# First token tile's projection and norms beside the last pair of heads, sums of weights through TensorE, eight more block buffers, two projection banks

**Profiler page.** One profiled execution on the slowest core, in us unless ns is written; L12 is line 12 of the kernel. 1 busy time (PEld: TensorE's weight loads), 2 busy tenths in 40 slices (PEclk: granted clock), 3 DMA queues, 4 the chain that ended last, 5 costly groups with the idle time before them and its releaser, 6 DMA issues.

```text
span 1445.7 us, 24022 instructions; the slowest of 8 cores (1415.7 to 1445.7 us)
## 1 busy us (share of the span) xinstructions
PE 1241.0 (86%) x8064; PEld 499.7 (35%) x8064; DVE 816.6 (56%) x1137; ACT 588.1 (41%) x738; POOL 244.1 (17%) x385
## 2 busy tenths in 40 slices
PE   1889989998999998005799999999999999999984
PEld 0443323232233322002344444444444444444431
DVE  3674635354666688813566556665566556665531
ACT  1224868787688788001312332133222332133220
POOL 4230011010111211001102220222112220222002
PEclk9999999999999999557899999999999999999997
DMA  9659998898777888770155546555655647455554
GB/s 207 178 176 203 245 211 259 175 263 156 196 197 207 220 252 259 249 232 23 37 134 136 139 124 178 126 134 146 146 153 132 139 131 175 131 125 148 130 146 116
DMA packets 203687, 243.34 MB, mean 168 GB/s; under 512 B 92960, under 2 KB 167200, under 8 KB 203568
## 3 DMA queue, kind: packets, MB, share of 16 engines
q1 hardware_dynamic: 198624, 228.90, 60.0%
q0 software_dynamic: 4944, 12.90, 5.3%
HBM read 212.58 MB, written 16.91 MB: 159 GB/s over the span
## 4 chain that ended last, share of the span: by engine, by line
PE 40%; DMA 28%; DVE 16%; issue 7%; ACT 6%; POOL 1%; SPq 1%; DVEq 1%; POOLq 0%; ACTq 0%
PE ps_g L608 12%; PE ps_u L611 11%; PE ps_dn L623 11%; DMA chunk<-wuT 8%; DMA chunk<-wgT 8%; DMA chunk<-wdT 7%; DVE stage L713 3%; ACT gu_i L971 3%; DVE wacc L686 3%; PE ps_pj L596 2%; PE ps_v L506 2%; DMA x_sb<-x 2%; DVE wg_sb L713 1%; ACT g_act L965 1%; DMA b_bc<-lnb_row 1%
## 5 line engine op out<-in xcount | busy, mean ns | idle before, releaser
L928 ACT ACTIVATE p_sb<-ps_s 128x1024 bf16<-128x1024 f32 (+1 forms) x320 | 280.0, 900 | 62.6 <-PE ps_s L556 50.7
L608 PE MATMUL ps_g<-wg_sb,xq_fm 128*128 128x512 fp8e4 x1024 | 245.3, 383 | 32.2 <-DMA xq_fm<-xq_tm 30.4
L623 PE MATMUL ps_dn<-wd_sb,gq_fm 128*128 128x512 fp8e4 x1024 | 238.0, 381 | 15.1 <-ACT ob L977 12.4
L611 PE MATMUL ps_u<-wu_sb,xq_fm 128*128 128x512 fp8e4 x1024 | 243.7, 381 | 0.0
L808 DVE TENSOR_TENSOR gu<-g_act,ps_u 128x512 f32<-128x512 bf16 x128 | 87.5, 684 | 242.6 <-ACT g_act L965 242.6
L965 ACT ACTIVATE g_act<-ps_g,rsg 128x512 bf16<-128x512 f32 x128 | 87.0, 681 | 315.2 <-PE ps_u L611 315.2
L686 DVE TENSOR_REDUCE wacc<-chunk 128x1 f32<-128x1024 f32 x96 | 116.4, 1218 | 99.7 <-DMA chunk<-wdT 45.1
L608 PEld LDWEIGHTS ps_g<-wg_sb,xq_fm 128*128 128x128 bf16 x1024 | 100.5, 98 | 156.2 <-issue 38.7
L623 PEld LDWEIGHTS ps_dn<-wd_sb,gq_fm 128*128 128x128 bf16 x1024 | 100.3, 98 | 138.2 <-issue 19.6
L611 PEld LDWEIGHTS ps_u<-wu_sb,xq_fm 128*128 128x128 bf16 x1024 | 100.8, 98 | 122.7 <-issue 3.4
L551 PE MATMUL ps_s<-oT,k_sb 64*64 64x512 bf16 (+3 forms) x1280 | 122.9, 371 | 13.7 <-issue 8.1
(11 more groups left out here) (88 smaller groups left out, 1107.7 us busy)
## 6 DMA issues: line engine op xcount, KB each, us to landing
wd_sb<-wd_q SPq DMA_DIRECT2D x128, 512.0 KB, 3.9
chunk<-wgT SPq DMA_DIRECT2D x64, 512.0 KB, 5.9
chunk<-wuT SPq DMA_DIRECT2D x64, 512.0 KB, 6.0
chunk<-wdT SPq DMA_DIRECT2D x64, 512.0 KB, 5.3
x_sb<-x SPq DMA_DIRECT2D x16, 512.0 KB, 5.9
xr<-x SPq DMA_DIRECT2D x16, 512.0 KB, 4.6
out<-ob SPq DMA_DIRECT2D x16, 512.0 KB, 3.0
w<-rpb_bf POOLq DMA_DIRECT2D x16, 264.0 KB, 7.5
```

The source lines that it names most:

```text
L608: E.matmul(ps_g[k % 2][:], xq_fm[:, t % 2, kc, :], wg_sb[:, kc, k * 512:(k + 1) * 512], start=(kc == 0), stop=(kc == 7))
L611: mm = E.matmul(ps_u[k % 2][:], xq_fm[:, t % 2, kc, :], wu_sb[:, kc, k * 512:(k + 1) * 512], start=(kc == 0), stop=(kc == 7))
L623: mm = E.matmul(ps_dn[:, fh * 512:(fh + 1) * 512], gq_fm[:, kc, :], wd_sb[:, pi % 4, kc - 4 * i, fh * 512:(fh + 1) * 512], start=(kc == 0) ...
L928: E.activation(p_sb[:, gg % 3, :, 0:n], ps_s[gg % 2][:, :, 0:n], AF.Exp, scale=1.0).then_inc(a_exp, 1)
```

**Timings so far.**

| | us |
|---|---|
| median of 3 runs | 1458.52 (1453.63 to 1458.85) |
| the profiled execution, its own time | 1447.3 |
| span of its slowest core, core 5 | 1445.7 |
| spans of the eight cores | 1415.7 to 1445.7 |

**Reference program.**

```python
def _L0_attn_ref(x, W_w, W_b, proj_w, proj_b, ln_g, ln_b, rpb):
    qkv = x @ W_w.T + W_b
    q, k, v = ...            # 16 heads of 64
    attn = jnp.einsum('bhqd,bhkd->bhqk', q, k) / jnp.sqrt(jnp.float32(d))
    attn = jnp.where(causal[None, None], -jnp.inf, attn)
    attn = attn + bias[None]           # bias[h,i,j] = rpb[j - i + s - 1, h]
    o = jnp.einsum('bhqk,bhkd->bhqd', softmax(attn), v)
    y = x + o @ proj_w.T + proj_b
    return layernorm(y) * ln_g + ln_b

def _weight_quant(w):                  # weights become -1, 0, 1 times a scale
    scale = 1.0 / jnp.clip(jnp.mean(jnp.abs(w)), 1e-05)
    return jnp.clip(jnp.round(w * scale), -1.0, 1.0) / scale

def _act_quant(x):                     # a row becomes integers times a scale
    scale = 127.0 / jnp.clip(jnp.max(jnp.abs(x), axis=-1, keepdims=True), 1e-05)
    return jnp.clip(jnp.round(x * scale), -128.0, 127.0) / scale

def _L0_ffn_ref(x, w_gate, w_up, w_down):      # bitlinear: act_quant(x) @ weight_quant(w).T
    return bitlinear(silu(bitlinear(x, w_gate)) * bitlinear(x, w_up), w_down)

# x: 8 x 2048 x 1024 float32; w_gate, w_up: 4096 x 1024; w_down: 1024 x 4096
x = x + _layernorm(_L0_attn_ref(_layernorm(x), ...))
x = x + _layernorm(_L0_ffn_ref(_layernorm(x), w_gate, w_up, w_down))
```

**Patch.** Blocks 14 to 95 of the weight stream rotate over twelve buffers instead of four; the eight new ones lie where x and the value weights lay. The partition sums of a matrix go through a TensorE matmul with a matrix of ones, placed at three groups of attention. The projection of token tile 0 is placed at group 291, inside the last pair of heads, its input and the three broadcast rows are loaded on GpSimd's queue when the last pair begins, and its norms stand on VectorE directly behind the last weight block. The up weights are read back from ScalarE's queue at group 286. The projection alternates between two PSUM banks. To make room, the buffers of the last stage are laid over other ones.

```diff
+def block_slots():
+    order = list(range(4, 12)) + list(range(4))
+    slots = [u % 4 if u < 14 or u >= 96 else order[(u - 14) % 12] for u in range(NU)]
...
+SLOT, BEFORE, TURN = block_slots()
+MEAN_AT = (112, 165, 218)
+FIRST_PROJ = PER_PAIR * (NP - 1) + 11
+UP_AT = PER_PAIR * (NP - 1) + 6
...
+        region(e1, [("chunk_more", [128, 8, D], F32, 4)])
...
-            ps_pj = psum(m, "ps_pj", [128, 512])
+            ps_pj = [psum(m, f"ps_pj{i}", [128, 512]) for i in range(2)]
...
+        def held(u):
+            return chunk[:, SLOT[u], :] if SLOT[u] < 4 else chunk_more[:, SLOT[u] - 4, :]
...
             def load_block(u):
...
-                if u >= 4:
-                    E.wait_ge(v_wu, u - 3)
+                if BEFORE[u] is not None:
+                    E.wait_ge(v_wu, BEFORE[u] + 1)
+                elif u >= 4:
+                    E.wait_ge(v_xn, NT)
+                    E.wait_ge(t_v, NT)
...
-                if u in (36, 68, 100):
-                    store_sum((u - 36) // 32)
-                if u in (40, 72, 104):
-                    load_sums((u - 40) // 32)
...
# gpsimd_program
             for hp in range(NP):
                 for qd in range(4):
+                    if 4 * hp + qd == 4 * NP - 2:
+                        rstd(0, mv1, rs1, v_mv1, p_rs1)
+                        rstd(0, mv2, rs2, v_mv2, p_rs2)
+                    if 4 * hp + qd == 4 * NP - 1:
+                        rstd(0, mv3, rs3, v_mv3, p_rs3)
                     normalize(4 * hp + qd)
...
+                if hp == NP - 2:
+                    E.wait_ge(t_sm, NSMALL)
+                    E.wait_ge(t_s, PER_PAIR * (NP - 1))
+                    E.dma_start(out=xr[:], in_=x_in[0:128, :]).then_inc(l_first, 16)
+                    E.dma_start(out=pb_bc[:], ...).then_inc(l_bc, 16)
+                    E.dma_start(out=g_bc[:], ...).then_inc(l_bc, 16)
+                    E.dma_start(out=b_bc[:], ...).then_inc(l_bc, 16)
...
# tensor_program
+                if kind == "mean":
+                    E.wait_ge(v_wsum, a + 1)
+                    E.matmul(ps_sm[n % 2][:, 0:1], ones_f[:], wsum[:, a:a + 1], start=True, stop=True).then_inc(t_sm, 1)
+                    return
...
+            def project(t, fh):
+                i = 2 * t + fh
+                if i >= 2:
+                    E.wait_ge(v_y, i - 1)
+                for hp in range(NP):
+                    mm = E.matmul(ps_pj[fh][:], oT[:, hp, t * 128:(t + 1) * 128], ...)
+                mm.then_inc(t_pj, 1)
...
+                    if gg - LAG == FIRST_PROJ:
+                        E.wait_ge(l_wp, 16)
+                        E.wait_ge(p_o, 4 * NP - 3)
+                        E.wait_ge(a_sm, NSMALL)
+                        project(0, 0)
+                        project(0, 1)
...
             E.wait_ge(l_wu, 32)
-            E.wait_ge(v_wu, NU)
+            E.wait_ge(v_wu, 128)
             E.wait_ge(a_exp, NG)
-            E.wait_ge(a_ln, 4 * NP)
-            E.wait_ge(a_osb, 4 * NP)
...
# vector_program
             def mean_of(mat):
-                E.wait_ge(l_mean, 16 * (mat + 1))
-                own.inc(E.tensor_reduce(mw[:, mat:mat + 1], wrow[:, mat, :], AX.X, OP.add))
-                own.wait(E)
+                E.wait_ge(a_sm, SMALL.index(("mean", mat, 0)) + 1)
...
+            E.wait_ge(l_first, 16)
             E.wait_ge(l_bc, 48)
+            E.wait_ge(v_wu, NU)
+            own.inc(E.tensor_scalar(yb[:], xr[:], rsx[:, 0:1], nbx[:, 0:1], OP.mult, OP.add))
+            own.wait(E)
+            own.inc(E.tensor_tensor(yb[:], yb[:], pb_bc[:], OP.add))
+            own.wait(E)
             add_proj(0, 0)
             add_proj(0, 1)
             stats_y(0)
             norm_y(0)
             residual(0)
             scale_x1(0)
-            round_x1(0)
+            E.wait_ge(v_sx, 1)
+            own.inc(E.tensor_scalar(yb[:], yb[:], sx[:, 0:1], MAGIC, OP.mult, OP.add))
+            own.wait(E)
+            E.tensor_scalar(xq_tm[:], yb[:], MAGIC, None, OP.subtract).then_inc(v_xq, 1)
...
# scalar_program
+            def load_up():
+                E.wait_ge(t_sm, NSMALL)
+                for i in range(4):
+                    E.wait_ge(s_st[i], 16 * 8)
+                for i in range(2):
+                    E.dma_start(out=wu_sb[:, 4 * i:4 * i + 4, :].bitcast(BF16), ...).then_inc(l_wu, 16)
...
+                if gg == UP_AT:
+                    load_up()
```

More of the change, by code:

```diff
@@ L25 @@
 NEG = -1.0e30
+MAGIC = 12582912.0
 GROUPS = [(hp, qd, kt) for hp in range(NP) for qd in range(4) for kt in range(4 * qd + 4)]
@@ L61 @@
 U_EARLY = 10
+def block_slots():
+    order = list(range(4, 12)) + list(range(4))
+    slots = [u % 4 if u < 14 or u >= 96 else order[(u - 14) % 12] for u in range(NU)]
+    before, turn, last, count = [], [], {}, {}
+    for u, k in enumerate(slots):
+        before.append(last.get(k))
+        count[k] = count.get(k, 0) + 1
+        turn.append(count[k])
+        last[k] = u
+    return slots, before, turn
+SLOT, BEFORE, TURN = block_slots()
+MEAN_AT = (112, 165, 218)
+FIRST_PROJ = PER_PAIR * (NP - 1) + 11
+UP_AT = PER_PAIR * (NP - 1) + 6
 def small_uses():
@@ L71, in small_uses @@
         if hp + 1 < NP and kt == 2 * qd + 1:
-            at[gg] = len(order)
+            at.setdefault(gg, []).append(len(order))
             order.append(("k", hp + 1, qd))
         if hp + 1 < NP and last_of_quarter(gg):
-            at[gg] = len(order)
+            at.setdefault(gg, []).append(len(order))
             order.append(("q", hp + 1, qd))
+        if gg in MEAN_AT:
+            at.setdefault(gg, []).append(len(order))
+            order.append(("mean", MEAN_AT.index(gg), 0))
     return order, at
@@ L127, in build @@
     wu_dram = nc.dram_tensor("wu_q", [D, INNER], F8, kind="Internal").ap()
-    mean_dram = nc.dram_tensor("mean_w", [3, 128], F32, kind="Internal").ap()
     wd_dram = nc.dram_tensor("wd_q", [INNER, D], F8, kind="Internal").ap()
@@ L151, in build @@
                                                      sem("a_rec"), sem("a_osb"), sem("p_o"))
-        l_ch, v_wu, v_c1, s_st = sems("l_ch", 4), sem("v_wu"), sem("v_c1"), sems("s_st", 4)
-        v_wsum, s_mean, l_mean, v_mean = sem("v_wsum"), sem("s_mean"), sem("l_mean"), sem("v_mean")
+        l_ch, v_wu, v_c1, s_st = sems("l_ch", 12), sem("v_wu"), sem("v_c1"), sems("s_st", 4)
+        v_wsum, v_mean = sem("v_wsum"), sem("v_mean")
         l_wp, l_wu, l_wd, t_wd = sem("l_wp"), sem("l_wu"), sems("l_wd", 4), sem("t_wd")
-        l_bc, l_xr, a_xpb, p_xpb = sem("l_bc"), sem("l_xr"), sem("a_xpb"), sem("p_xpb")
+        l_bc, l_first, l_xr, a_xpb, p_xpb = sem("l_bc"), sem("l_first"), sem("l_xr"), sem("a_xpb"), sem("p_xpb")
         t_pj, v_y, v_mv1, p_rs1, v_mv2, p_rs2 = (sem("t_pj"), sem("v_y"), sem("v_mv1"), sem("p_rs1"),
@@ L183, in build @@
             ("id_bf", [128, 128], BF16, 2), ("j_bf", [128, 64], BF16, 2), ("ones_bf", [128, 64], BF16, 2),
-            ("wrow", [128, 3, 128], F32, 4), ("wb_sb", [128, 24], F32, 4), ("wbq_sb", [128, 8], F32, 4),
+            ("ones_f", [128, 128], F32, 4), ("wb_sb", [128, 24], F32, 4), ("wbq_sb", [128, 8], F32, 4),
             ("neghalf", [128, 1], F32, 4), ("mvx", [128, NT, 2], F32, 4), ("rsx", [128, NT], F32, 4),
@@ L203, in build @@
         e6 = region(e5, [("mask_sb", [128, 128], F32, 4)])
[L204 to L209, removed]
+        region(offset["v_sb"], [("wd_sb", [128, 4, 4, D], F8, 1), ("gu", [128, INNER], F32, 4)])
+        region(offset["k_sb"], [("xr", [128, D], F32, 4), ("gq_tm", [128, 2, D], BF16, 2)])
+        region(offset["w2"], [("pb_bc", [128, D], F32, 4)])
+        region(offset["w2"] + 2 * (S + 64), [("ob", [128, D], F32, 4)])
+        region(offset["p_sb"], [("gq_fm", [128, 32, 128], BF16, 2)])
+        region(offset["wqk_bf"], [("g_bc", [128, D], F32, 4), ("b_bc", [128, D], F32, 4)])
+        region(offset["chunk"], [("yb", [128, D], F32, 4), ("x1b", [128, 3, D], F32, 4)])
+        region(offset["c1"], [("xq_tm", [128, D], BF16, 2), ("xq_fm", [128, 2, 8, 128], BF16, 2), ("g_act", [128, 2, 512], BF16, 2)])
+        assert e6 <= 229344 and 4 * (S + 64) <= offset["p_sb"] - offset["w2"], e6
         region(offset["yb"], [("yb_i", [128, D], I32, 4)])
         region(offset["gu"], [("gu_i", [128, INNER], I32, 4)])
-        (id_bf, j_bf, ones_bf, wrow, wb_sb, wbq_sb, neghalf, mask_sb) = (place[n] for n in (
-            "id_bf", "j_bf", "ones_bf", "wrow", "wb_sb", "wbq_sb", "neghalf", "mask_sb"))
+        (id_bf, j_bf, ones_bf, ones_f, wb_sb, wbq_sb, neghalf, mask_sb) = (place[n] for n in (
+            "id_bf", "j_bf", "ones_bf", "ones_f", "wb_sb", "wbq_sb", "neghalf", "mask_sb"))
         (mvx, rsx, nbx, st6, wacc, wsum, mw, th, nth) = (place[n] for n in (
@@ L224, in build @@
             "wd_sb", "xr", "yb", "x1b", "xq_tm", "xq_fm", "gu", "g_act", "gq_tm", "gq_fm", "ob"))
-        (g_bc, b_bc, pb_bc, yb_i, gu_i) = (place[n] for n in ("g_bc", "b_bc", "pb_bc", "yb_i", "gu_i"))
```

(113 more changed lines are left out.)

**Estimate beforehand.** The weight path until 613 us, then broadcasts and first-tile norms until 667 us, then TensorE were taken to bind. Gains of 61 us up to the first gate matmul and 14 us later, 75 off 1458.5, gave 1383 us (1355 to 1412).

**Effect.** Run time went down by 5.9%.

| | before | after |
|---|---|---|
| median of 6 runs each, us | 1453.12 | 1371.87 |
| ratio of the runs, 95% interval | | 0.9412 [0.9358, 0.9466] |
| profiled execution, us | 1447.3 | 1358.87 |
| span of its slowest core, us | 1445.7 (core 5) | 1357.3 (core 1) |
| spans of the cores, us | 1415.7 to 1445.7 | 1341.3 to 1357.3 |

In two of the six runs after, one die ran at a lower clock (1428 and 1490 us), and the ratio leaves them out: the median of the other four is 1365.15 us. By the ratio the change takes 85 us off. The profiled execution after is the quickest of its runs, some 6 us under that median, so a difference of moments taken from it can exceed the one by the ratio by as much.

What follows compares the result with a forecast made beforehand.

Steps and rivals of the forecast that it cites:

- the weight path: DMA into VectorE: sum round trips go, eight more buffers fill gaps; last block near 578 us instead of 613.
- the first tile: After the last block: 20.3 us of broadcast loads move ahead; first gate matmul at 606 us instead of 667.
- the later tiles: TensorE's waits for the projection's only bank, 17.0 us in thirteen tiles, go; 14 us counted as gain.
- 25 us from the sums: Weight path: gain from dropping the weight sums' four-byte stores and loads back, with eight more buffers, 25 us.
- 15 us from a third such round trip in the quantising: Weight path: removing a third store and load back, during the quantising, gains 15 us.
- Less 5 us for the early 4 MB up-weight load: Weight path: loading the 4 MB of up weights early costs 5 us of the gain.
- The last block near 578 us instead of 613: End of the weight path: last block near 578 us instead of 613, assuming 250 GB/s with eight cores reading.
- About 2 us and the 26 us: Behind the last block: about 2 us for input norm and bias, 26 us from first add to first gate matmul.
- Some 19 us in all, of which I count 14: Later tiles, projection's only bank: 14 of some 19 us counted, since the output's eviction stands close behind.
- GpSimd's last normalizations behind the first tile's chain: GpSimd's last two normalizations wait for the first tile's chain, but their readers come after it; no size given.
- The other way, a slower kernel: Whole kernel: the change makes it slower, 1466 us, with attention stretched by over 75 us; chance of slower 0.03.
- three conditions: Deeper queue gives no rate; up-weight load holds ScalarE's exponentials; late bias and weight loads stretch attention by over 75 us.

**Why the prediction held, and where its terms were off.**

The forecast was 1383 us (1355 to 1412) against a median of 1458.5, 75 us off; measured were 1371.87 against 1453.12 with more runs, ratio 0.9412, which is 85 us off. The mechanism was right in all three places, the weight path, the first tile and the later tiles; sizes were off, and three errors partly cancelled, which is luck.

The main cause of the outcome is that the partition sums of the weights no longer go through DRAM. Three stores of the sums and their loads back each slowed the stream of weight blocks. With four buffers as before, but the round trips gone, the sums end 33.8 us earlier (293.4 us instead of 327.2) and the quantising of the first matrix takes 10.7 us less (97.1 instead of 107.8). With the round trips put back alone into the changed kernel it took 1401.59 us, 0.9683 of the kernel before instead of 0.9412: some 39 of the 85 us. This second figure holds a cost that the kernel before hardly had: with up to twelve blocks under way a store took 35.9 us to land in the median instead of 14.1, and SyncE's queue stood still for it 40 to 50 us on each core, before 0 to 7. Put back one at a time, the round trips (39 us), the single bank (19), the four buffers (13) and the late loads (4, too few to tell from none) make 75 of the 85 us; the other 10 are not assigned.

- **"25 us from the sums."** Too small. The last block is summed at 281.7 us instead of 327.2, 45.5 us earlier. Crossing the two parts gives their shares: taking the round trips away is worth 31 to 34 us of the sums, going from four buffers to twelve 12 to 15 us. With four buffers alone put back, the ratio was 0.9499. The forecast of 25 us is about what the two visible holes in the transfer rate make up (an estimate from the rate in slices before: some 13 us each at 270 GB/s), so it left little for the rate between them. Over 126 to 330 us the mean rate of the cores rose from 231 to 240 GB/s to 273 to 280, so the assumption that eight cores can read at over 250 GB/s at once held.
- **"15 us from a third such round trip in the quantising."** Nearly right: the quantising of the first matrix shortened from 107.8 to 96.5 us, and with the round trips back it took 108.7. That is 11 to 12 us.
- **"Less 5 us for the early 4 MB up-weight load."** Too small. With that load issued after attention the last block came 11.6 us earlier and the kernel took 1348.32 us, ratio 0.9318. With the first tile's broadcast rows and input out of the way too, the last block came 16.8 us earlier. The prediction took a load beside busy queues as almost free, though the block stream there lives on transfer rate: VectorE fell from 23 busy us of 30 to 16.
- **"The last block near 578 us instead of 613."** The change on average over the cores was 37.4 us (600.5 to 563.1), where 35 were forecast: 20 us too few for the sums, 4 too many for the third trip, 12 too few for the loads. The sum was right because the errors offset each other; some 3 us of it stay unassigned.
- **"About 2 us and the 26 us" from last block to first gate matmul.** Right: 27.9 us on average, 54.4 before. Putting all the loads back behind the last block made it 49.5 us, so their place is 21.6 of the 26.5 us. The other 4.9 were not split by a run; on the slowest cores the first add stands 26.5 us ahead of the first gate matmul before and 24.2 after. With two projection banks VectorE no longer waits 3.5 us between the first tile's two adds; the rest of that chain is 1.3 us longer. That gain from the second bank is not in the prediction. Putting only the projection back behind attention changed nothing (0.942): the place of the projection, which stands first in the change's name, is worth nothing by itself, because TensorE is idle between the end of attention (556 us) and the first gate matmul (591 us). Net of the blocks that they delay, the early loads gain 4.8 us up to the first gate matmul (595.8 against 591.0).
- **"Some 19 us in all, of which I count 14."** The discount was wrong. From first gate to last down matmul the time fell by 19.2 us (765.2 to 746.0), and with one bank put back it was 765.4 again, ratio 0.9543. The output's eviction, which the prediction feared as the next wait, does not appear: TensorE waits 0.3 us in 600 us (672 to 1272 us, slowest core).
- **GpSimd's last normalizations behind the first tile's chain.** As forecast, no cost is seen: on the slowest cores the first gate matmul follows the first add by 24.2 us, before by 26.5.
- **The other way, a slower kernel.** None of its three conditions came about: the deeper queue did give rate (without the round trips, twelve buffers against four are worth 11.7 us of the sums), and attention, which the up-weight load and late loads were to hold up, ended earlier.

Not forecast: attention itself ends 12.4 us earlier on average. Stops of TensorE, of up to 8.5 us before, are gone, and they came back with the round trips. The end of attention is off the path in the changed kernel.

**What to carry to other kernels.**

Look for small transfers whose landing other work waits for: their price is not their bytes but the hole that they leave in a stream running at its rate. Here matmuls with a matrix of ones, six records of 0.26 us each, did the same job on the chip. When a load is moved earlier to hide it, ask whose bytes it displaces: here 16.8 of 21.6 us came straight back, and issuing the large one under the serial norms instead was worth a further 1% of the time. A wait that an engine meets once per tile, such as a single PSUM bank, is worth its full sum when no other wait stands close behind it: here 17.0 us of waits in thirteen tiles became 0.3.

**What the runs showed of the hardware.**

While a store of 128 four-byte pieces and its read-back to all partitions were under way, ordinary transfers slowed too. By the trace's packet records between 126 and 560 us, the 4,096-byte packets take 0.16 us in the median. Before, 70 to 140 of some 21,000 on each core took more than 2 us, up to 8.2 us; after, 0 to 6 of some 25,000, the longest 3.1 us. With the round trips back it was 50 to 124 on each core, up to 8.3 us.

The timing speaks for the store. With the round trips back, on the core that read back last (core 2, at 212, 285 and 354 us) 121 of the 124 slow packets began between store and read-back and none in the 25 us behind a read-back. On the core that read back first (core 4, at 190, 265 and 329 us) 24 of 71 came behind, while other cores' stores were still under way (each core by its own time). No run had the one without the other, so a share of the read-back is not excluded.

The Trainium skill, in "DMA: Bandwidth & Descriptors", section "Specifications", says that transfers under 512 bytes are done as read-modify-write. Whether that is why the store slows the rest, no run here shows. The same page's "Anatomy of one DMA — SWDGE (gpsimd) path" says, of DMAs on GpSimd's queue, that the semaphore fires only after the write's receipt, and that this "can cause a surprisingly long delay especially when the write target is HBM". This store went out on SyncE's queue and took 14.1 us to land in the median before; but its read-back, which writes no HBM, took 16.9 us, so the trace does not show that the receipt is the reason.

TensorE stopped in the midst of attention's matmuls with no semaphore to wait for, only in the two kernels with such round trips: the longest stop of a core was 2.4 to 8.5 us between 130 and 550 us, and at most 1.5 us on all 48 cores of the changed kernel and the five other runs. In the run with the round trips back a packet of the instruction queue took 3.4 us from 186.7 us on, where about 1 us is usual, and a stop of 4.4 us ended at 191.6. Slow fetching of instructions would fit there, but it is not shown: the slowest core before has stops of up to 5.1 us and no instruction packet of over 1.8 us.
